# A decoder layer on one core: x turned by DMA, weights turned by the host, all four blocks of exponentials added on GpSimd, the residual on VectorE

## The chip, the cores and the metric

The kernel runs on one core of a Trainium2 chip. Its time is the device time of one execution in microseconds (us); the profile and the trace come from one profiled execution. TensorE (PE) multiplies, VectorE (DVE) and ScalarE (ACT) read TensorE's results from PSUM, GpSimd (POOL) works on SBUF alone, and SyncE (SP) issues all DMAs here. Each engine works through its own list of instructions in order and waits at semaphores.

## The reference

The layer has three parts, each on a layer norm of x, with x of 16 x 512 x 1024. Only the first is changed:

```python
q = x @ Wq.T; k = x @ Wk.T; v = x @ Wv.T          # x: the layer norm of the layer's input
scores = einsum('bsqhd,bthd->bqhst', qh, kh) * scale   # 4 x 8 query heads of 32, 8 heads of k and v
probs = softmax(scores, axis=-1)
a_dot = einsum('bqhst,bthd->bsqhd', probs, vh)
sigma_q = elu(q)
a_mem = sigma_q @ memory / (sigma_q @ memory_norm)
w = sigmoid(memory_weight)
x = x + a_dot * (1 - w) + a_mem * w
```

Behind it come a gated long convolution with a filter `k` (the conv phase) and a quantised product with a weight matrix (the last phase).

## The kernel before

`filter_phase` splits the convolution's filter into halves and stores them. `attention_phase` then takes the 16 batch entries ("batches" here) one after the other; the first and the last are written out, the 14 between run in a loop on every engine (`loop_first_last`). All fp32 operands of the projections are split into two fp16 halves ("hi" and "lo"), and a product is made of three.

Before the first batch, 12 row blocks of the weights come in by DMA, TensorE turns them (L347), ACT writes the high half (L538) and VectorE the low one (L624). Then VectorE makes the statistics of x (L632 to L637) and normalises it in place (L641), TensorE turns it into one of three PSUM banks (`misc`, L360), ACT and VectorE split it (L542, L645).

A batch begins with 12 projection stages (`PROJ`: two of the keys, eight of the queries, two of the values) of 24 matmuls each. The halves of keys and queries are put in place by DMAs (L264). Then come eight head groups `g` of four heads, each in four steps `t`, one for each 128 keys. In a step TensorE makes the scores of 4 heads (L468), ACT their exponentials (L589), into `base` for t = 0 and in turn into the two blocks of `probs` for t = 1 to 3; TensorE sums the values weighted by them (`weighted`, L480). For the row maxima of group g + 2 it multiplies in the other orientation (L388) and VectorE takes the maxima (L667). GpSimd adds the blocks of t = 1 and 2 to `base` (L327), two instructions each. The sums of the exponentials are made by TensorE with a matrix of ones (`summed`, L491): one pass over the block of t = 3 and one over `base`, at t = 0 of the next group. VectorE copies them (L704), TensorE turns them and the weighted values (L414, L419), VectorE takes the reciprocal (L693), scales it by 1 - w (L695) and multiplies (L699), and GpSimd adds the result to the residual `xres` (L298).

In groups 3 and 4 VectorE also makes the next batch's statistics and normalises it, one row block of 128 in each step; from group 5 on TensorE turns it, 1/8 of its columns at a time (`XT_AT`). An exponential waits until its block of `probs` was added and multiplied, or, for t = 3, summed:

```python
if back % 3 == 2:
    act.wait_ge(filled, sum_end if g > 0 else b * FILLS + ND - TAIL)
else:
    act.wait_ge(av_tick, b * 32 + 4 * (back // 3) + back % 3 + 2)
    act.wait_ge(added, b * 32 + 4 * (back // 3) + 2 * (back % 3) + 2)
```

Of the kernel before, what the change touches and what calls it, by code (L numbers as in the profile page):

```python
# [4 lines left out]
P = 128  # L5
# [3 lines left out]
ALU = mybir.AluOpType  # L9
# [80 lines left out]
def fill_plan(has_next):  # L90
# [9 lines left out]
    for g in range(NG):  # L100
        for t in range(NS):
            if t == 1 and g + 1 < NG:
                n += 1
                at["rows", g + 1] = n
            n += 4 * (g + 2 < NG)
            n += g == NG - 1
            at["am3"] = n
            if has_next and (g, t) in XT_AT:
                n += 1
                at["xt"] = n  # L110
            n += (t == 0 and g > 0) + 2 * (t == 3 and g > 0)
            at["out", g - 1] = n
# [4 lines left out]

XT_AT = {(5, 3): 0, (6, 0): 1, (6, 1): 2, (6, 2): 3, (6, 3): 4, (7, 0): 5, (7, 1): 6, (7, 2): 7}


def attention_phase(nc, x, Wq, Wk, Wv, memory, memory_norm, memory_weight, ident, k_pad, toeplitz, toe_done, x1, nb):

    with ExitStack() as ctx:
# [21 lines left out]
        rsum = sb("a_rsum", [P, 2, 4 * NS])  # L145
        mixed = sb("a_mixed", [P, S])
# [11 lines left out]
        cell = sb("a_cell", [P, 1])  # L158
        mhalf = sb("a_mhalf", [P, NS])
# [8 lines left out]
        w_in = [sem(f"a_w_in{i}") for i in range(4)]  # L168
        w_done = sem("a_w_done")
        xin_in = sem("a_xin_in")  # L170
# [7 lines left out]
        hi_done = sem("a_hi_done")  # L178
        eq_done = sem("a_eq_done")
# [14 lines left out]
        w_filled = sem("a_w_filled")  # L194
        w_hi_done = sem("a_w_hi_done")
# [4 lines left out]
        quot_step = sem("a_quot_step")  # L200

        AT = fill_plan(True)
        FILLS = -(-AT["all"] // 3) * 3
        SKIP = FILLS - AT["all"]
        TAIL = 2 + SKIP
        HIS = 2 + 8 + 8
        N_W = E_ALL // P
# [7 lines left out]
        def w_rows(n):  # L215
            if n < ND:
                return Wq[n * P:(n + 1) * P, :]
            if n < ND + 2:
                return Wk[(n - ND) * P:(n - ND + 1) * P, :]
            return Wv[(n - ND - 2) * P:(n - ND - 1) * P, :]  # L220
# [6 lines left out]
        def _(sp):  # L227
            sp.dma_start(mixw[:, 0:1], memory_weight.rearrange("(a n) -> a n", a=1).to_broadcast([P, 1])).then_inc(const_in, 16)
            for c in range(2):
                sp.dma_start(mem[:, c, 0:DKV], memory[c * P:(c + 1) * P, :]).then_inc(const_in, 16)  # L230
                sp.dma_start(mem[:, c, DKV:DKV + 1], memory_norm[c * P:(c + 1) * P, :]).then_inc(const_in, 16)
            sp.dma_start(xin[:, :, :], x[0].rearrange("(t p) d -> p t d", p=P)).then_inc(xin_in, 16)

            for n in range(N_W):
                wait(sp, w_done, 2 * (n - 3))
                sp.dma_start(xres[:, n % 4, :], w_rows(n)).then_inc(w_in[n % 4], 16)
            for h in range(TOE_AHEAD):
                copy_toeplitz(sp, k_pad, toeplitz, toe_done, h)
            sp.wait_ge(w_done, 2 * N_W)

            def batch(b, has_prev, has_next):
                if has_next:

                    sp.wait_ge(filled, b * FILLS + ND - (FILLS - AT["xt"]) if has_prev else ND)
                    sp.dma_start(xin[:, :, :], x[b + 1].rearrange("(t p) d -> p t d", p=P)).then_inc(xin_in, 16)
# [4 lines left out]
                for n in range(5):  # L250
                    if n == 1:
                        if has_prev:
                            sp.wait_ge(x1_out, 16 * b)
                        sp.dma_start(xres[:, :, :], x[b].rearrange("(t p) d -> p t d", p=P)).then_inc(xres_in, 16)
# [10 lines left out]
                for g in range(NG):  # L265
                    sp.wait_ge(freed, b * FILLS + ND + fill_plan(has_next)["rows", g])
# [1415 lines left out]
```

## Time and profile before

| | us |
|---|---|
| median of 3 runs (lowest, highest) | 6946.67 (6938.26, 6955.93) |
| profiled execution: its time, its span | 6938.26, 6936.4 |
| first projection matmul | 75.88 |
| one batch of the loop | 215.03 |
| end of the attention phase, about | 3540 |
| TensorE, VectorE, ACT, GpSimd busy over the span | 6660.1, 5333.8, 2873.1, 3511.7 |

The numbers of the last row stand for the whole kernel; what a change in one stage is worth is read from that stage. Busy times of TensorE include the modelled ends of pipelined matmuls.

### The profile page before, as it was taken

How to read it: one execution, taken by the hardware profiler on the slowest of the kernel's cores; microseconds unless marked ns; L12 is line 12 of the kernel's file. 1: busy time of each engine (PE TensorE's matmuls, PEld its weight loads, DVE VectorE, ACT ScalarE, POOL GpSimd, SP SyncE). 2: the span in 40 equal slices, each digit the busy share in tenths (PEclk: the TensorE clock that was granted, in tenths of full speed). 3: DMA queues.
4: the chain of work that ended last, by engine and by line, in shares of the span. 5: the costliest groups of instructions: out<-in, count | busy, mean ns of one | idle time of the engine just before them, and what ended most of it. 6: DMA issues, size and time to landing. Idle time of an engine off the chain costs nothing. (4 is left out here: it accounts for less than half of the span.)

```text
span 6936.4 us, 104541 instructions
## 1 busy us (share of the span) xinstructions
PE 6660.1 (96%) x34660; PEld 3037.5 (44%) x34660; DVE 5333.8 (77%) x7167; ACT 2873.1 (41%) x3779; POOL 3511.7 (51%) x1882
## 2 busy tenths in 40 slices
PE   6999999999999999999979999999999999999899
PEld 4334443344433444334434444444444444444344
DVE  4677556675566755677579999999999999999788
ACT  2443334433344333443344444444444444444211
POOL 0554334543355433554457666666766666676100
PEclk9999999999999999999989999999999999999999
DMA  3101111011110111101122222222222222222577
GB/s 115 51 23 48 60 60 51 23 48 60 60 51 23 48 60 60 51 23 48 48 66 81 79 73 82 83 83 79 81 79 75 79 83 83 79 81 71 142 184 174
DMA packets 276431, 493.67 MB, mean 71 GB/s; under 512 B 96400, under 2 KB 191120, under 8 KB 275920
## 3 DMA queue, kind: packets, MB, share of 16 engines
q1 hardware_dynamic: 275920, 486.79, 23.4%
q8 instruction: 329, 5.39, 0.3%
q14 instruction: 182, 1.49, 0.1%
HBM read 305.30 MB, written 147.29 MB: 65 GB/s over the span
## 5 line engine op out<-in xcount | busy, mean ns | idle before, releaser
L327 POOL TENSOR_TENSOR a_base<-a_base,a_probs 128x1024 f32<-128x1024 f32 x512 | 1203.4, 2382 | 695.4 <-ACT a_probs L589 695.4
L1018 POOL TENSOR_TENSOR c_z<-c_z 128x1024 f32<-128x1024 f32 (+1 forms) x512 | 1096.6, 2142 | 845.3 <-DVE c_z L1293 825.1
L667 DVE TENSOR_REDUCE a_max<-a_ps 128x1 f32<-128x512 f32 x2048 | 1317.5, 683 | 175.0 <-PE a_ps L388 172.1
L1081 PE MATMUL c_y<-c_u_hi,c_toe 128*128 128x512 f16 x3584 | 1359.6, 379 | 6.7 <-DVE c_z L1293 4.7
L1082 PE MATMUL c_y<-c_u_lo,c_toe 128*128 128x512 f16 x3584 | 1359.3, 379 | 0.0
L1083 PE MATMUL c_y<-c_u_hi,c_toe 128*128 128x512 f16 x3584 | 1359.1, 379 | 0.0
L589 ACT ACTIVATE a_probs<-a_score 128x1024 f32<-128x1024 f32 x768 | 784.9, 1024 | 516.2 <-PE a_score L468 480.1
L1293 DVE TENSOR_TENSOR c_z<-c_y,c_cT 128x512 f32<-128x512 f32 x1024 | 678.9, 681 | 178.0 <-PE c_y L1083 172.6
L388 PE MATMUL a_ps<-a_ks,a_qs 96*128 96x512 f16 x2048 | 727.8, 387 | 77.6 <-DVE a_max L667 70.5
L1172 ACT ACTIVATE c_u_hi<-c_u 128x1024 f16<-128x1024 f32 x512 | 539.9, 1055 | 599.2 <-DVE c_u L1267 589.8
L1285 DVE TENSOR_TENSOR c_u_lo<-c_u,c_u_hi 128x1024 f16<-128x1024 f32 x512 | 760.4, 1495 | 3.0 <-ACT c_u_hi L1172 3.0
L1267 DVE TENSOR_TENSOR c_u<-c_bv,c_cT 128x1024 f32<-128x1024 f32 x512 | 611.0, 1214 | 40.3 <-PE c_bv L1060 40.3
L468 PE MATMUL a_score<-a_qs,a_ks 97*128 97x512 f16 x2048 | 620.0, 384 | 10.4 <-DVE a_v L730 9.8
L313 POOL TENSOR_TENSOR a_sq<-a_eq,a_rq 128x512 f32<-128x512 f32 x128 | 161.8, 1264 | 882.7 <-DVE a_eq L727 882.7
L723 DVE SCALAR_TENSOR_TENSOR a_qk_lo<-a_score,a_qk_hi 128x512 f16<-128x512 f32 x160 | 110.6, 691 | 616.1 <-ACT a_rq L565 389.6
L365 PE MATMUL a_score<-a_xT_hi,a_w_hi 128*128 128x512 f16 x1280 | 495.5, 387 | 49.6 <-issue 47.2
L1081 PEld LDWEIGHTS c_y<-c_u_hi,c_toe 128*128 128x128 f16 x3584 | 350.8, 98 | 429.2 <-issue 22.8
L1083 PEld LDWEIGHTS c_y<-c_u_hi,c_toe 128*128 128x128 f16 x3584 | 350.9, 98 | 423.6 <-issue 1.4
L1082 PEld LDWEIGHTS c_y<-c_u_lo,c_toe 128*128 128x128 f16 x3584 | 350.9, 98 | 421.6 <-issue 22.0
L560 ACT ACTIVATE a_qk_hi<-a_score 128x512 f16<-128x512 f32 x160 | 95.5, 597 | 1002.2 <-PE a_score L367 997.1
L388 PEld LDWEIGHTS a_ps<-a_ks,a_qs 96*128 96x128 f16 x2048 | 198.8, 97 | 693.3 <-DVE a_max L667 480.4
L366 PE MATMUL a_score<-a_xT_lo,a_w_hi 128*128 128x512 f16 x1280 | 494.3, 386 | 0.0
(149 smaller groups left out, 10427.2 us busy)
## 6 DMA issues: line engine op xcount, KB each, us to landing
c_toe<-toeplitz_halves SPq DMA_DIRECT2D x64, 704.0 KB, 5.7
a_xin<-in_x SPq DMA_DIRECT2D x16, 2048.0 KB, 7.8
a_xres<-in_x SPq DMA_DIRECT2D x16, 2048.0 KB, 8.2
a_qs<-a_qk_hi SPq DMA_DIRECT2D x512, 64.0 KB, 2.0
x_rows<-a_xres SPq DMA_DIRECT2D x16, 2048.0 KB, 6.8
c_xr<-x_rows SPq DMA_DIRECT2D x64, 512.0 KB, 7.3
c_cT<-in_ctx_T SPq DMA_DIRECT2D x64, 512.0 KB, 3.7
c_cr<-in_ctx SPq DMA_DIRECT2D x64, 512.0 KB, 5.1
```

Source lines behind the costliest of these rows:

```text
L327: nc.gpsimd.tensor_tensor(base[:, g % 2, heads, :], base[:, g % 2, heads, :], block_of(g, t)[:, heads, :], ALU.add).then_inc(added, 1)
L388: nc.tensor.matmul(bank[:, :], qs[0:3 * DH, 4 * g + chunk, c * P:(c + 1) * P], ks[0:3 * DH, (g % 2) * 4 + chunk, :], start=True, stop=True ...
L468: m = nc.tensor.matmul(score[pair][:, i, :], ks[0:3 * DH + 1, (g % 2) * 4 + j, t * P:(t + 1) * P], qs[0:3 * DH + 1, 4 * g + j, :], start=T ...
L589: nc.scalar.activation(block_of(g, t)[:, 2 * pair:2 * pair + 2, :], score[pair][:, :, :], ACT.Exp, scale=DH ** -0.5 / (QK_S * QK_S)).then_ ...
L667: nc.vector.reduce_max(maxima[:, g % 2, chunk, c:c + 1], bank[:, :], AX_X).then_inc(freed, 1)
L1018: nc.gpsimd.tensor_tensor(zz[:, :, 0:width], zz[:, :, 0:width], zz[:, :, width:2 * width], ALU.add).then_inc(tree_step, 1)
L1081: nc.tensor.matmul(out[:, :], w_hi, hi[:, cols], start=first, stop=False, skip_group_check=True)
L1082: nc.tensor.matmul(out[:, :], w_hi, lo[:, cols], start=False, stop=False, skip_group_check=True)
L1083: return nc.tensor.matmul(out[:, :], w_lo, hi[:, cols], start=False, stop=True, skip_group_check=True)
L1267: nc.vector.tensor_tensor(u[:, slot(q, name), :].rearrange("p (b i j) -> p b i j", i=HX, j=HX), bankV[:, at // 4, at % 4 * P:(at % 4 + 1) ...
L1285: nc.vector.tensor_tensor(lo, u[:, slot(q, name), :], hi, ALU.subtract).then_inc(lo_done, 1)
L1293: nc.vector.tensor_tensor(z[:, g % 2, place % 4, :].rearrange("p (e j) -> p e j", j=HX), src[:, :].rearrange("p (e j) -> p e j", j=HX), cT ...
```

## The change

Six things change, all in the attention phase and ahead of it.

1. The weights are given turned (`W_T`) and come in as six chunks of 256 columns, each 128 x 8 x 256, into space that is used later (`xres`, `probs`, `base`). ACT and VectorE split a chunk from SBUF; two chunks before the first batch, four in its first stages. TensorE turns no weights.
2. x is split before it is turned: ACT and VectorE make the halves from the normalised rows in SBUF, 128 x 1024 at a time (`xn_hi`, `xn_lo`; `XN_AT` says in which steps), and SyncE turns each half with a DMA transpose (`turn`). TensorE turns no x.
3. GpSimd adds the blocks of t = 1, 2 and 3, six instructions a group. One pass of ones over `base` is left, at t = 2 of the next group (`SUM_AT`); for group 7 it follows the next batch's first key.
4. The scaling by 1 - w moves into the copy of the values, and VectorE adds the result to `xres`; `mixed` now shares the space of `eq`.
5. `filter_phase` goes: GpSimd splits the filter before the first batch. The first Toeplitz copies are issued in the last batch.
6. SyncE's loop over the batches is written out.

```diff
+SUM_AT = 2
+ADDS = 6
+XN_AT = {(5, 2): 0, (6, 0): 1, (6, 2): 2, (7, 0): 3}
+CHUNKS = [4, 0, 1, 2, 3, 5]
...
         @block.sync
+            def load_rows(b):
+                for st in range(NS):
+                    sp.dma_start(xin[:, st, :], x[b, st * P:(st + 1) * P, :]).then_inc(xin_in[st], 16)
+            def turn(n, halves, st):
+                for part, half in enumerate((xT_hi, xT_lo)):
+                    sp.wait_ge((xn_hi_done, xn_lo_done)[part], n * NS + st + 1)
+                    sp.dma_start_transpose(half[:, :, st * P:(st + 1) * P], halves[:, part, :]).then_inc(xT_in, 16)
+            load_rows(0)
...
+            for n in range(len(CHUNKS)):
+                sp.dma_start(w_raw(n), W_rows[:, :, w_columns(n)]).then_inc(w_in[n], 16)
...
+            for st in range(NS):
+                turn(0, first_halves(st), st)
...
                 for g in range(NG):
-                    sp.wait_ge(freed, b * FILLS + ND + fill_plan(has_next)["rows", g])
+                    if g == 7 and has_next:
+                        sp.wait_ge(pr_filled, (b + 1) * 12)
+                        turn(b + 1, xs, 0)
+                        turn(b + 1, xs, 1)
+                    sp.wait_ge(freed, b * FILLS + AT["rows", g])
                     sp.dma_start(qs[3 * DH:3 * DH + 1, 4 * g:4 * g + 4, :], mrow[:, g % 2, :]).then_inc(ms_in[g % 2], 16)
+                    if g == 7 and has_next:
+                        turn(b + 1, xs, 2)
+                        turn(b + 1, xs, 3)
+                    if not has_next and 2 <= g < 2 + TOE_AHEAD:
+                        copy_toeplitz(sp, k_pad, toeplitz, toe_done, g - 2)
...
         @block.gpsimd
                 for g in range(NG):
-                    if g > 1:
-                        add_mixed(g - 2, b * FILLS + ND + at["out", g - 2])
-                    for t in (1, 2):
+                    for t in (1, 2, 3):
...
         @block.tensor
-                pe.wait_ge(hi_done, (b + 1) * 8 + b * 10)
-                pe.wait_ge(freed, b * FILLS + ND - TAIL if has_prev else ND)
+                pe.wait_ge(xT_in, 32 * NS * (b + 1))
+                def summed(n, slot, f):
+                    bank = fill(f)
+                    pe.wait_ge(added, ADDS * (n + 1))
+                    for j in range(4):
+                        m = nc.tensor.matmul(bank[DH * j:DH * j + DH, :], ones[:, :], base[:, slot, j, :], start=True, stop=True)
+                    m.then_inc(filled, 1)
...
                     if stage == "k0" and has_prev:
-                        out_transposes(b * NG - 1, b * FILLS + ND - TAIL, Count(b * FILLS + ND - TAIL, ND - TAIL), 1 + SKIP)
+                        summed(b * NG - 1, 1, Count(b * FILLS - TAIL, -TAIL))
+                    if stage == "k1" and has_prev:
+                        out_transposes(b * NG - 1, b * FILLS - TAIL + 1, Count(b * FILLS - TAIL + 1, 1 - TAIL), 1 + SKIP)
...
         @block.scalar
+            def xn_hi(n, halves, st):
+                act.wait_ge(norm_done, n * NS + st + 1)
+                if halves is xs:
+                    act.wait_ge(xT_in, 32 * (n * NS + st))
+                nc.scalar.activation(halves[:, 0, :], xin[:, st, :], ACT.Copy, scale=XN_S).then_inc(xn_hi_done, 1)
...
-                            if back % 3 == 2:
-                                act.wait_ge(filled, sum_end if g > 0 else b * FILLS + ND - TAIL)
-                            else:
-                                act.wait_ge(av_tick, b * 32 + 4 * (back // 3) + back % 3 + 2)
-                                act.wait_ge(added, b * 32 + 4 * (back // 3) + 2 * (back % 3) + 2)
+                            act.wait_ge(av_tick, b * 32 + 4 * (back // 3) + back % 3 + 2)
+                            act.wait_ge(added, ADDS * (b * NG + back // 3) + 2 * (back % 3) + 2)
...
         @block.vector
+            def xn_lo(n, halves, st):
+                dve.wait_ge(xn_hi_done, n * NS + st + 1)
+                nc.vector.scalar_tensor_tensor(out=halves[:, 1, :], in0=xin[:, st, :], scalar=XN_S, in1=halves[:, 0, :],
+                                               op0=ALU.mult, op1=ALU.subtract).then_inc(xn_lo_done, 1)
...
-                    nc.vector.tensor_scalar(rsum[:, 1, :], rsum[:, 0, :], mixw[:, 4:5], None, ALU.mult).then_inc(quot_step, 1)
...
+                    part = xres[:, :, g * P:(g + 1) * P]
+                    nc.vector.tensor_tensor(part, part, mixed.rearrange("p (s e) -> p s e", s=NS), ALU.add).then_inc(x1_done, 1)
```

How the order moves is seen at three places. First GpSimd's list of the first batch, whose groups are written out: `a_sq` is the elu, `a_base<-a_base,a_probs` the additions, `a_xres<-a_xres,a_mixed` the residual. Before:

```order
L313 TENSOR_TENSOR a_sq<-a_eq,a_rq 128x512 x8
L327 TENSOR_TENSOR a_base<-a_base,a_probs 128x1024 x8
L298 TENSOR_TENSOR a_xres<-a_xres,a_mixed 128x4x128
L327 TENSOR_TENSOR a_base<-a_base,a_probs 128x1024 x4
L298 TENSOR_TENSOR a_xres<-a_xres,a_mixed 128x4x128
L327 TENSOR_TENSOR a_base<-a_base,a_probs 128x1024 x4
L289 TENSOR_TENSOR a_rstd<-a_veps,a_mhalf 128x4
```

Now, from the filter's last instruction on:

```order
L343 TENSOR_TENSOR a_qs<-a_sq,a_qs 64x1920
L355 TENSOR_TENSOR a_sq<-a_eq,a_rq 128x512 x8
L367 TENSOR_TENSOR a_base<-a_base,a_probs 128x1024 x24
L332 TENSOR_TENSOR a_rstd<-a_veps,a_mhalf 128x4
L367 TENSOR_TENSOR a_base<-a_base,a_probs 128x1024 x24
```

Six additions stand in each group, and the residuals are gone from this list.

Second VectorE in groups 5 and 6 of the first batch, from the rows that go out for group 6 (`a_mrow`) to those for group 7; `a_xT_lo` and `a_xs` are the low halves of the next x. Before:

```order
L688 TENSOR_SCALAR a_mrow<-a_ps 16x128
L667 TENSOR_REDUCE a_max<-a_ps 128x1 x12
L645 SCALAR_TENSOR_TENSOR a_xT_lo<-a_ps,a_xT_hi 128x512
L693 RECIPROCAL a_rsum<-a_ps 128x16
L695 TENSOR_SCALAR a_rsum<-a_rsum,a_mixw 128x16
L699 TENSOR_TENSOR a_mixed<-a_ps,a_rsum 128x512
L645 SCALAR_TENSOR_TENSOR a_xT_lo<-a_ps,a_xT_hi 128x512
L704 COPY a_sumT<-a_ps 128x512
L688 TENSOR_SCALAR a_mrow<-a_ps 16x128
```

Now:

```order
L704 TENSOR_SCALAR a_mrow<-a_ps 16x128
L683 TENSOR_REDUCE a_max<-a_ps 128x1 x8
L659 SCALAR_TENSOR_TENSOR a_xs<-a_xin,a_xs 128x1024
L723 COPY a_sumT<-a_ps 128x512
L683 TENSOR_REDUCE a_max<-a_ps 128x1 x4
L709 RECIPROCAL a_rsum<-a_ps 128x16
L715 TENSOR_TENSOR a_eq<-a_ps,a_rsum 128x512
L719 TENSOR_TENSOR a_xres<-a_xres,a_eq 128x4x128
L659 SCALAR_TENSOR_TENSOR a_xs<-a_xin,a_xs 128x1024
L704 TENSOR_SCALAR a_mrow<-a_ps 16x128
```

The low halves read SBUF and are twice as long, the copy of the sums comes before the last maxima, and the residual stands where the scaling stood, behind the product.

Third TensorE at the loop's end, where group 7 is followed by the next batch's first key (L54 is the loop's branch). Before:

```order
L414 MATMUL a_ps<-ident,a_sumT 128x4 x4
L39 REGISTER_ALU
L419 MATMUL a_ps<-ident,a_oT 128x128 x4
L474 REGISTER_ALU
L480 MATMUL a_ps<-a_probs,a_v 32x512 x4
L39 REGISTER_ALU
L491 MATMUL a_ps<-a_probs,a_ones 32x512 x4
L489 REGISTER_ALU
L491 MATMUL a_ps<-a_base,a_ones 32x512 x4
L54 REGISTER_ALU
L54 COMPARE_AND_BRANCH
L365 MATMUL a_score<-a_xT_hi,a_w_hi 128x512
```

Now:

```order
L438 MATMUL a_ps<-ident,a_sumT 128x4 x4
L443 MATMUL a_ps<-ident,a_oT 128x128 x4
L502 REGISTER_ALU
L508 MATMUL a_ps<-a_probs,a_v 32x512 x4
L54 REGISTER_ALU
L54 COMPARE_AND_BRANCH
L387 MATMUL a_score<-a_xT_hi,a_w_hi 128x512
```

Both passes of ones have left this place; the one that is left stands at the loop's beginning, behind the first key.

## Rows read from the trace of the kernel before

**Rows 1.** The page, its first line and part 1 (busy, share, instructions).

```profile
span 6936.4 us, 104541 instructions
...
PE 6660.1 (96%) x34660; PEld 3037.5 (44%) x34660; DVE 5333.8 (77%) x7167; ACT 2873.1 (41%) x3779; POOL 3511.7 (51%) x1882
```

**Rows 2.** Windows of one batch: length, busy of each engine, clock, DMA.

```profile
601.75:615.54 13.79, 13.79 (x84) 3.88 (x83) 11.02 (x18) 8.68 (x9) 9.30 (x4) 1.00 0.01 2
615.54:631.10 15.56, 15.36 (x96) 5.20 (x95) 12.92 (x21) 8.67 (x9) 10.57 (x6) 1.00 0.01 1
...
646.64:664.67 18.03, 16.09 (x96) 5.20 (x95) 16.73 (x35) 8.68 (x9) 11.57 (x6) 1.00 0.01 2
664.67:682.42 17.75, 15.61 (x96) 5.19 (x95) 15.91 (x24) 8.68 (x9) 11.44 (x5) 1.00 0.00 1
...
697.59:711.95 14.36, 13.88 (x98) 6.16 (x97) 6.31 (x11) 10.45 (x13) 10.59 (x6) 1.00 0.01 2
...
sum 215.03, PE 204.88 PEld 90.52 DVE 138.91 ACT 87.02 POOL 96.56; mean PE 18.63 PEld 8.23 DVE 12.63 ACT 7.91 POOL 8.78
```

**Rows 3.** Waits in the same batch: waiter, releaser, total us, times, longest.

```profile
PEld a_ps L388 <- DVE a_max L667: 29.1, 42, 2.2
...
ACT a_probs L589 <- POOL a_base L327: 2.2, 6, 0.7
```

**Rows 4.** Timeline of TensorE, the batch's end: start, us, instruction, idle before.

```profile
726.73 0.39 PE L365 MATMUL a_score<-a_xT_hi,a_w_hi 128*128 128x512 f16 x1 [3.06 <-issue]
```

**Rows 5.** Windows of TensorE: length, busy, granted clock, DMA.

```profile
3572.00:3576.00 4.00, 1.68 (x4) 0.70 0.00 0
727.50:731.00 3.50, 3.50 (x11) 0.53 0.01 2
```

**Rows 6.** Timeline of TensorE before the first batch.

```profile
67.81 0.45 PE L360 MATMUL a_ps<-ident,a_xin 128*128 128x128 f32 x1 [11.52 <-DVE a_xin L641]
...
75.88 0.58 PE L365 MATMUL a_score<-a_xT_hi,a_w_hi 128*128 128x512 f16 x1 [1.50 <-DVE a_xT_lo L645]
```

**Rows 7.** Windows at the start, columns as in rows 2 (last: GB/s).

```profile
16.00:25.00 9.00, 0.00 (x0) 0.00 (x0) 0.47 (x3) 0.20 (x1) 1.04 (x1) 1.00 0.95 352
```

**Rows 8.** Line L1488, the last phase's DMA transposes of 128 x 1024.

```profile
DMA to landing us min/median/max: 3.1/3.4/4.2
```

**Rows 9.** Line L1285, conv phase: duration ns min/median/max.

```profile
L1285 DVE TENSOR_TENSOR c_u_lo<-c_u,c_u_hi x512: 1205/1212/3001, 3560.3 to 6411.2; 128x1024 f16<-128x1024 f32 x171
```

**Rows 10.** Timeline of TensorE in groups 1 and 6 of this batch.

```profile
627.00 1.06 PE L491 MATMUL a_ps<-a_probs,a_ones 128*32 128x512 f32 x8 [0.20 <-DVE a_max L667]
...
628.74 0.38 PE L405 MATMUL a_ps<-ident,a_max 128*16 128x128 f32 x2
...
697.74 0.60 PE L360 MATMUL a_ps<-ident,a_xin 128*128 128x128 f32 x4
698.18 0.38 PE L468 MATMUL a_score<-a_qs,a_ks 97*128 97x512 f16 x1
```

**Rows 11.** Timeline of GpSimd: the additions of group 5.

```profile
682.42 9.28 POOL L327 TENSOR_TENSOR a_base<-a_base,a_probs 128x1024 f32<-128x1024 f32 x4 [4.00 <-ACT a_probs L589]
```

**Rows 12.** Timeline of VectorE: scaling in groups 1 and 3, normalising in group 4.

```profile
623.69 1.18 DVE L695 TENSOR_SCALAR a_rsum<-a_rsum,a_mixw 128x16 f32<-128x16 f32 x1
...
658.21 0.23 DVE L695 TENSOR_SCALAR a_rsum<-a_rsum,a_mixw 128x16 f32<-128x16 f32 x1
...
669.89 2.75 DVE L641 TENSOR_SCALAR a_xin<-a_xin,a_mv,a_rstd 128x1024 f32<-128x1024 f32 x1
```

**Rows 13.** Groups by shape on GpSimd, 3712.3:3713.5 (L1285 runs) and 3721:3723.3 (none).

```profile
L1018 POOL TENSOR_TENSOR c_z<-c_z 128x512 f32<-128x512 f32 x1 | 2.1, 2143 | 0.1
...
L1018 POOL TENSOR_TENSOR c_z<-c_z 128x512 f32<-128x512 f32 x1 | 1.3, 1282 | 0.1
```

**Rows 14.** The page, part 5: the exponentials (busy, mean ns, idle before).

```profile
L589 ACT ACTIVATE a_probs<-a_score 128x1024 f32<-128x1024 f32 x768 | 784.9, 1024 | 516.2 <-PE a_score L468 480.1
```

**Rows 15.** Waits of SyncE over the whole trace.

```profile
SPq L267 <- DVE a_mrow L688: 1609.6, 112, 18.8
```

More of the change, by code:

```diff
@@ L231, in _ @@
[L231 to L239, printed above, removed]
+                sp.dma_start(mem[:, c, 0:DKV], memory[c * P:(c + 1) * P, :]).then_inc(mem_in, 16)
@@ new lines, in _, with store @@
+                sp.dma_start(mem[:, c, DKV:DKV + 1], memory_norm[c * P:(c + 1) * P, :]).then_inc(mem_in, 16)
+            for st in range(NS):
+                turn(0, first_halves(st), st)
+            for part, half in enumerate((k_hi, k_lo)):
+                sp.wait_ge(k_step, 3 + part)
+                sp.dma_start(k_pad[:, part, :], half).then_inc(k_out, 16)
+            sp.wait_ge(k_out, 32)
+            def store(b, mixes):
+                sp.wait_ge(x1_done, mixes)
+                sp.dma_start(x1[b].rearrange("(t p) d -> p t d", p=P), xres[:, :, :]).then_inc(x1_out, 16)
@@ L338, in _ @@
         def _(pe):
[L339 removed]
+            pe.wait_ge(const_in, 16 * 2)
+            pe.wait_ge(mem_in, 16 * 4)
             pe.wait_ge(ready, 3)
[L342 to L349 removed]
             def fill(f):
@@ L355, in fill @@
                 return misc[(f.start + f.n - 1) % 3]
-            def xn_transposes(f, kk):
-                bank = fill(f)
-                for st in range(NS):
-                    m = nc.tensor.transpose(bank[:, st * P:(st + 1) * P], xin[:, st, kk * P:(kk + 1) * P], ident[:, :])
-                m.then_inc(filled, 1)
             def three(out, lhs_hi, lhs_lo, rhs_hi, rhs_lo, first, last):
@@ L440, in batch @@
                     bank = proj_bank()
+                    if not has_prev and at % 2 == 0:
+                        pe.wait_ge(w_done, at // 2 + 1)
                     for n in range(2 * ND):
@@ L482, in weighted @@
                     m.then_inc(av_tick, 1)
-                def summed(g):
-                    bank = fill(f)
-                    for src, first in ((block_of(g, 3), True), (base[:, g % 2, :, :], False)):
-                        if not first:
-                            pe.wait_ge(added, b * 32 + 4 * g + 4)
-                        for j in range(4):
-                            m = nc.tensor.matmul(bank[DH * j:DH * j + DH, :], ones[:, :], src[:, j, :], start=first, stop=not first)
-                    m.then_inc(filled, 1)
                 for g in range(NG):
@@ L1659 @@
     for name in _INS:
-        a = np.asarray(inputs[name.removesuffix("_T")])
+        if name == "L0_attn_W_T":
+            a = np.concatenate([np.asarray(inputs[f"L0_attn_W{part}"]) for part in "qkv"]).T
+        else:
+            a = np.asarray(inputs[name.removesuffix("_T")])
         if name == "fside_S2_0":
```

267 lines of the change are left out of this document (113 added, 154 removed).

## The prediction

> **What bounds the kernel now.** I read the page first for the whole: TensorE is busy 96% of the span of 6936.4 us [rows 1]. Only the attention phase changes, up to about 3540 us, so I then cut one steady batch of it into head groups with the table of windows [rows 2]; each stretch there begins where GpSimd's first addition of a group begins. The reader should compare the busy times of one stretch with its length. In the stretch of group 1 (15.56 us) TensorE is busy 15.36, VectorE 12.92, GpSimd 10.57: TensorE is the bound. In those of groups 3 and 4 (18.03 and 17.75 us) VectorE is busy 16.73 and 15.91 and TensorE less than the stretch: there VectorE is the bound, since it also takes the next batch's statistics and normalises it. Group 6 (14.36 us) is TensorE again. A batch takes 215.03 us, and 14 of the 16 run in one loop. The table of waits for that batch says that the engines are already tied together: weight loads of the maxima's products wait 29.1 us for VectorE's maxima, and exponentials wait 2.2 us for GpSimd's additions [rows 3]. At a batch's end TensorE stands still for 3.06 us, and after it the granted clock is 0.53 (nearly all at 1.2 GHz) for 3.5 us [rows 4, 5]. Before the first batch there are 75.88 us in which no projection runs [rows 6].
>
> **The change, part by part.** All terms are against the profiled execution, 6938.26 us; the median of the three runs, 6946.67, is 8.4 us above it.
>
> *The start.* The 96 weight transposes go, and with them the order weights, then statistics, then transposes. What stays in line is x, the statistics and normalising (the 11.52 us for which TensorE waits ahead of its first transpose of x [rows 6]), then splitting and the DMA transposes. Loads of x and weights, 2.1 and 6.3 MB, now go out at once. At the 352 GB/s that loads reached in the old start [rows 7] they take 24 us; their pieces are smaller here (1 KB instead of 4 KB rows of the weights), so I keep 200 GB/s, 42 us, as the other end. The transposes stand behind them in the one queue and land 3.4 us after their issue by the transposes of the last phase [rows 8]. The engines' own chain ends near 30 us (x there at 8 or so, 11.5, four low halves and two weight chunks at 1.2 us per 1024 columns [rows 9]). So the first projection starts between 30 and 46 us. I take 36: **-40 us** (-30 to -46). The weights' other four chunks are split inside the first projections, on ACT and VectorE, which have room there.
>
> *Groups 0 to 2.* The two passes of ones take 1.74 us (627.00 to 628.74 [rows 10]); one is left, 0.87. GpSimd gets six additions a group in place of four. Four took 9.28 us [rows 11], so six take 13.92. VectorE gets the residual, an addition of 128x512 with two SBUF inputs, and loses the scaling of the sums, which took 1.18 us in a steady group although it has only 16 columns [rows 12].
>
> Here a price is hidden. The scaling took that long, and normalising took 2.75 us, because each began while GpSimd was adding [rows 12]. In the next phase VectorE's 128x1024 subtraction with two SBUF inputs takes 1.212 us as a rule and up to 3.0, and a GpSimd addition of 128x512 takes 2.143 us in place of 1.282 where such a subtraction is in front of it [rows 9, 13]. So each blocks the other: VectorE waits for the rest of the running addition (0 to 2.3 us, half of it, 1.15, on the mean when GpSimd never rests), and GpSimd's next addition is then 0.86 us late for 1024 columns, for 512 I take 0.4 (0 to 0.86). The Trainium skill's "SBUF — State Buffer", section "Who interferes with whom", says the same: a VectorE instruction with two SBUF inputs and a GpSimd one that reads SBUF exclude each other for a whole instruction. By that rule the change moves onto VectorE just what collides, and fills GpSimd; these rows agree with it, only that GpSimd is not late by the whole subtraction. By the rule alone it would be late by 1.2 and 0.6 us, groups 5 to 7 below would take 2.0 us more, and the sum be 30 us higher.
>
> So a steady group needs on TensorE 15.56 - 0.87 = 14.7 us, on GpSimd 13.92 + 0.4 = 14.3, on VectorE 12.92 - 1.18 + 0.6 + 1.15 = 13.5. TensorE still decides, by little: -0.9 in groups 1 and 2. Group 0 loses its whole pass (the sums that it held move to group 1): -1.7. GpSimd falls behind there, but `probs` has two blocks, which lets it be some 2 us late. Together **-3.4 us** (0 to -4).
>
> *Groups 3 and 4.* VectorE is the bound. Two residuals at 0.6 + 1.15, less two scalings, which here met no addition (0.23 each [rows 12]), are +3.0. The normalising will meet additions more often than once: +1. Against it VectorE idled 1.3 and 1.8 us in these stretches [rows 2], and TensorE's part of them gets shorter: of these 3.1 I give back 1.8. **+2.2 us** (0 to +6).
>
> *Groups 5 to 7 and the next batch's first key.* The 32 transposes of x go. A bank of four took 0.44 us (697.74 to 698.18 [rows 10]), so eight free 3.5 us of TensorE. But GpSimd is the bound now: group 5 takes 13.92 + 0.4 + two low halves of x at 0.86 each = 16.0, group 6 as much, group 7 14.3, together 46.3 us. The last exponentials may start when the addition of two blocks earlier is done, 36.7 us after group 5's first addition; two of them at 1.02 [rows 14] and eight products (0.87, as one pass of ones) make 39.6. TensorE then goes back to its loop's start, and I keep the 3.06 us for that, since the last matmul of the old loop had also ended before: 42.7. Before it was 726.73 - 682.42 = 44.3 [rows 4, 11]. The last pass of ones now follows this key: +0.87; it needs GpSimd's end at 46.3 us and comes at about 49, so the wait is covered by the key's own 24 matmuls. **-0.7 us** (+4 to -6; -5 more if nothing blocks). The DMA transposes land 3.4 us after issue, a group ahead of their use, and cost nothing; without that cover each late one would hold ACT at the next high half, and with it the exponentials.
>
> *What else moves.* SyncE gets 8 transposes a batch and its loop written out; it waits 1609.6 us for maxima rows in the old trace [rows 15], so there is room. The residual's end, and so the store of x1, stays where it was, after the second key. The filter's preparation goes to GpSimd before it has work, the Toeplitz copies to the last batch, between row transfers: 0. In the last batch nothing is transposed before or after; its longer additions cost about what the short pass saves: 0.
>
> **Sum.** A batch: -3.4 + 2.2 - 0.7 = -1.9; 15 of them -28. With the start -68: 6938 - 68 = 6870, and about 6880 as a median.
>
> **The rivals.**
> *Nothing blocks.* If GpSimd's additions slip in between, groups 5 to 7 take 41.8 us, 4.5 less, and groups 3 and 4 stay: -8.6 a batch, 6938 - 40 - 129 = 6769; half of that, 6830, is more likely. Against it: every collision that I found in rows 12 and 13 cost its price.
> *The three engines add up.* At 14.7, 14.3 and 13.5 us none has slack; VectorE's wait holds back the maxima's banks, TensorE the exponentials, these GpSimd. If the steady groups gain nothing and the rest stands, a batch is +1.5 and the time 6938 - 40 + 22 = 6920, median 6928.
> *GpSimd becomes the bound in all eight groups (the other side).* Place: `added`, on which exponentials and the pass of ones wait. Price: seven residuals a batch that each cost the path 1.15 + 0.6, with no relief elsewhere, +12, less 5 of TensorE's shorter passes: +7 a batch, 6938 - 40 + 105 = 7003. It decides from +2.7 a batch on, where the start is used up, that is when additions take 15.1 us a group in place of 14.3.
> *The clock.* In groups 6 and 7 TensorE will work about 11.7 of 16 us. After the idle batch end the clock was half, and where it was busy 1.68 of 4 us the granted clock was 0.70 [rows 5]. Below about 0.75 TensorE would need the 16 us itself, and at half clock some 5 us more in each of the two groups: +10 a batch, 7048. "TensorE: Matmul & The Clock Gate" of the Trainium skill, Part 1, says that the slow clock is the default and activity lifts it; no row shows a batch with this little work.
> *The start gives nothing.* If the transposes wait for more than I think, 46 us: 6 to 10 us less, 6890.
>
> **How the numbers follow.** My forecast 0.45 (its own range 6845 to 6925); less blocking, 6780 to 6845, 0.18; no gain in the groups, 6920 to 6960, 0.20; GpSimd or the clock, 6960 to 7050, 0.12; a weak start alone, 0.05. A measurement of this kernel tells some 0.3%, 21 us, from no change: faster is under 6926. That holds for the first two cases, the last, and a third of the third: 0.75; same 0.13; slower 0.12. The range 6805 to 6955 leaves out some 0.07 below, of the second case, and the 0.12 above.
>
> **What the profile will show.** First projection matmul near 36 us. Additions six in a row at 2.32, up to 3.2 behind a low half. The residual 0.6 to 3 us, by where it falls. Stretches: groups 1 and 2 14.7, 3 and 4 together 38, 5 and 6 16.0. Exponentials in groups 6 and 7 waiting for additions, not for TensorE. The batch end still idle near 3 us. Wrong would be: a batch over 217 us; a first matmul past 50; ACT waiting at the high halves for transposes; a granted clock under 0.8 in groups 6 and 7.

## The result: slower by 3.7%, and the profile after

The changed kernel takes 7206.33 us (median of 4 runs, 7203.43 to 7212.8), the kernel before 6946.39 in the same comparison: ratio 1.0373, 95% interval 1.0357 to 1.0389. The prediction, 6880 with 6805 to 6955, was wrong in sign and size. The page, first line and part 1, answers to [rows 1]:

```profile
span 7201.6 us, 101282 instructions
...
PE 6669.8 (93%) x33028; PEld 2950.8 (41%) x33028; DVE 5594.8 (78%) x7081; ACT 2858.9 (40%) x3697; POOL 4018.7 (56%) x2015
```

TensorE has 1632 matmuls fewer and is busy 10 us longer. The windows of one batch, cut as in [rows 2] at GpSimd's first addition of each group, show where:

```profile
606.65:620.54 13.89, 13.64 (x74) 3.95 (x72) 11.71 (x20) 9.63 (x10) 13.89 (x6) 1.00 0.01 2
620.54:640.30 19.76, 15.10 (x80) 4.43 (x80) 16.13 (x19) 7.74 (x9) 13.92 (x7) 0.88 0.01 1
640.30:656.48 16.18, 15.77 (x88) 5.20 (x87) 13.47 (x24) 8.68 (x9) 14.41 (x6) 0.93 0.00 0
656.48:677.50 21.02, 17.28 (x87) 4.94 (x86) 19.24 (x37) 8.68 (x9) 14.95 (x7) 0.90 0.01 2
677.50:699.97 22.47, 19.72 (x88) 6.36 (x87) 19.33 (x24) 8.68 (x9) 14.84 (x7) 0.79 0.00 1
699.97:718.60 18.63, 15.94 (x84) 4.95 (x83) 14.68 (x17) 10.62 (x12) 14.90 (x6) 0.91 0.15 29
718.60:735.06 16.46, 14.72 (x91) 5.60 (x91) 8.51 (x14) 11.04 (x12) 16.46 (x7) 1.00 0.53 89
...
sum 237.68, PE 212.33 PEld 87.81 DVE 156.12 ACT 86.30 POOL 127.84; mean PE 26.54 PEld 10.98 DVE 19.51 ACT 10.79 POOL 15.98
```

This batch takes 22.65 us more than that of [rows 2]; over the 15 batches that have a successor it is 19.2 us. TensorE stands still for 25.4 us of it (before 10.2), and its granted clock falls to 0.79 to 0.93 in the groups behind a stall. GpSimd is busy without a pause in the stretches of groups 0 and 6, and rests 6 to 8 us in those of 1, 3 and 4, so it isn't the bound everywhere. The timeline of VectorE from that batch, groups 1, 3, 4 and 7 (L719 is the residual, L655 the normalising):

```profile
629.25 5.76 DVE L719 TENSOR_TENSOR a_xres<-a_xres,a_eq 128x512 f32<-128x512 f32 x1
...
671.52 0.69 DVE L719 TENSOR_TENSOR a_xres<-a_xres,a_eq 128x512 f32<-128x512 f32 x1
...
685.15 2.76 DVE L655 TENSOR_SCALAR a_xin<-a_xin,a_mv,a_rstd 128x1024 f32<-128x1024 f32 x1
...
742.07 2.83 DVE L719 TENSOR_TENSOR a_xres<-a_xres,a_eq 128x512 f32<-128x512 f32 x1
```

A residual that meets no addition takes 0.69 us. That of group 0 takes 5.76, and ends 635.01, 0.55 us after the third of the additions that stand in the first row here (GpSimd); it sat out two whole ones. TensorE meanwhile has no free bank for the maxima (second row), and its granted clock, 1.00 up to 634.40, is 0.60 from there to 640.30 and 0.50, which is 1.2 GHz, from 636 to 642 (third block):

```profile
627.51 6.95 POOL L367 TENSOR_TENSOR a_base<-a_base,a_probs 128x1024 f32<-128x1024 f32 x3
```

```profile
635.67 0.61 PE L404 MATMUL a_ps<-a_ks,a_qs 96*128 96x512 f16 x1 [4.66 <-DVE a_max L683]
```

```profile
629.00:634.40 5.40, 2.01 (x13) 0.44 (x12) 5.37 (x2) 2.54 (x3) 5.40 (x3) 1.00 0.00 0
634.40:640.30 5.90, 4.63 (x15) 0.90 (x16) 3.80 (x7) 1.02 (x1) 0.06 (x1) 0.60 0.01 3
636.00:642.00 6.00, 6.00 (x19) 1.40 (x19) 2.89 (x6) 1.40 (x2) 1.70 (x1) 0.50 0.01 3
```

At the batch's end, SyncE's queue of the changed kernel and then of the kernel before; the first products of the next keys are at 745.65 and at 726.73 [rows 4]:

```profile
763.50 0.38 SPq L275 DMA_DIRECT2D x_rows<-a_xres  x1
763.92 2.09 SPq L302 DMA_DIRECT2D a_ks<-a_qk_hi  x2
```

```profile
738.14 0.41 SPq L272 DMA_DIRECT2D x_rows<-a_xres  x1
741.61 2.05 SPq L264 DMA_DIRECT2D a_ks<-a_qk_hi  x2
```

The store of x1 went out 11.4 us behind the first key, and now goes 17.9 us behind it; the copies of the halves of keys and queries stand behind it in that queue, and TensorE waits for them at the first maxima of the fifth query:

```profile
787.04 0.61 PE L404 MATMUL a_ps<-a_ks,a_qs 96*128 96x512 f16 x1 [3.28 <-DMA a_qs<-a_qk_hi]
```

In all batches that wait is 51.2 us; before, it was 4.3 us, once (total us, times, longest; now, then before):

```profile
PE a_ps L404 <- DMA a_qs<-a_qk_hi: 51.2, 14, 4.3
PE a_ps L388 <- DMA a_qs<-a_qk_hi: 4.3, 1, 4.3
```

The start did about what was forecast; the first projection matmul:

```profile
40.85 0.58 PE L387 MATMUL a_score<-a_xT_hi,a_w_hi 128*128 128x512 f16 x1 [40.85 <-DMA a_xT_lo<-a_qs]
```

### The profile page after: what moved, and what is told of

It is laid out like the page before. It is cut to its first block and busy times, and to the rows that moved or that the text cites. A ratio compares the mean times of both kernels' runs of the same rounds, so it can differ in the third digit from the quotient of the medians.

```text
span 7201.6 us, 101282 instructions
## 1 busy us (share of the span) xinstructions
PE 6669.8 (93%) x33028; PEld 2950.8 (41%) x33028; DVE 5594.8 (78%) x7081; ACT 2858.9 (40%) x3697; POOL 4018.7 (56%) x2015
## 5 line engine op out<-in xcount | busy, mean ns | idle before, releaser
L367 POOL TENSOR_TENSOR a_base<-a_base,a_probs 128x1024 f32<-128x1024 f32 x768 | 1858.4, 2455 | 635.6 <-ACT a_probs L607 412.2
L607 ACT ACTIVATE a_probs<-a_score 128x1024 f32<-128x1024 f32 x768 | 779.5, 1024 | 683.7 <-PE a_score L496 600.6
L404 PE MATMUL a_ps<-a_ks,a_qs 96*128 96x512 f16 x2048 | 762.6, 398 | 282.8 <-DVE a_max L683 174.9
L496 PE MATMUL a_score<-a_qs,a_ks 97*128 97x512 f16 x2048 | 658.9, 405 | 13.3 <-DVE a_v L751 10.7
```

Of the source, the lines that this page charges most:

```text
L367: nc.gpsimd.tensor_tensor(base[:, g % 2, heads, :], base[:, g % 2, heads, :], block_of(g, t)[:, heads, :], ALU.add).then_inc(added, 1)
L404: nc.tensor.matmul(bank[:, :], qs[0:3 * DH, 4 * g + chunk, c * P:(c + 1) * P], ks[0:3 * DH, (g % 2) * 4 + chunk, :], start=True, stop=True ...
L496: m = nc.tensor.matmul(score[pair][:, i, :], ks[0:3 * DH + 1, (g % 2) * 4 + j, t * P:(t + 1) * P], qs[0:3 * DH + 1, 4 * g + j, :], start=T ...
L607: nc.scalar.activation(block_of(g, t)[:, 2 * pair:2 * pair + 2, :], score[pair][:, :, :], ACT.Exp, scale=DH ** -0.5 / (QK_S * QK_S)).then_ ...
```

## The experiments

Theory A: VectorE's instructions that collide with GpSimd's additions cost the batch, each at its place. Theory B: GpSimd has too much work with six additions. Theory C: x by DMA costs by itself. Theory D, which came up with e3: the late store does. The table goes from the first exponential of a group's t = 0 to that of the next group's, in us, as means over the 15 batches that have a successor; the last stretch is group 7, the batch's end and the next projections. They come from the profiled execution, whose time lies within 15 us of the median in the table, but for e1, whose profiled execution took 7115 us. Ratios are to the kernel before, with their intervals.

| | g0 | g1 | g2 | g3 | g4 | g5 | g6 | g7, end | batch | time | ratio |
|---|---|---|---|---|---|---|---|---|---|---|---|
| before | 11.3 | 15.2 | 15.5 | 17.6 | 18.7 | 16.8 | 13.7 | 107.5 | 216.3 | 6946 | |
| changed | 11.3 | 14.8 | 21.7 | 17.5 | 23.2 | 20.3 | 16.2 | 110.6 | 235.5 | 7206 | 1.037 (1.036-1.039) |
| e1 | 11.3 | 14.8 | 14.8 | 16.7 | 25.6 | 19.2 | 15.6 | 112.2 | 230.2 | 7090 | 1.022 (1.019-1.024) |
| e2 | 11.3 | 15.2 | 15.3 | 17.3 | 19.5 | 19.6 | 14.1 | 110.1 | 222.4 | 6991 | 1.008 (1.005-1.010) |
| e3 | 11.3 | 15.2 | 15.2 | 17.6 | 18.5 | 20.3 | 14.2 | 111.7 | 224.0 | 7005 | 1.009 (1.006-1.012) |
| e4 | 11.3 | 14.8 | 14.8 | 16.7 | 23.0 | 20.9 | 15.6 | 109.7 | 226.8 | 7064 | 1.018 (1.016-1.021) |
| e5 | 11.3 | 15.2 | 15.2 | 17.4 | 19.6 | 19.7 | 14.1 | 104.3 | 217.1 | 6910 | 0.996 (0.994-0.997) |
| e6 | 11.3 | 14.8 | 15.0 | 16.7 | 19.2 | 17.3 | 15.0 | 109.8 | 219.1 | 6958 | 1.002 (1.001-1.004) |
| e7 | 11.3 | 14.8 | 22.1 | 17.2 | 19.7 | 18.4 | 15.5 | 110.8 | 229.7 | 7105 | 1.024 (1.021-1.027) |
| e8 | 11.3 | 15.2 | 15.2 | 17.4 | 16.4 | 18.6 | 14.1 | 104.6 | 212.9 | 6847 | 0.987 (0.984-0.990) |
| e9 | 11.3 | 15.2 | 15.2 | 17.3 | 16.5 | 15.0 | 15.1 | 108.5 | 214.1 | 6867 | 0.991 (0.989-0.993) |
| e10 | 11.3 | 15.2 | 15.2 | 17.3 | 16.5 | 19.0 | 14.3 | 116.1 | 224.9 | 7025 | 1.013 (1.012-1.015) |
| e11 | 11.3 | 14.8 | 23.6 | 16.9 | 21.1 | 17.3 | 15.1 | 110.8 | 230.9 | 7137 | 1.030 (1.027-1.032) |
| e12 | 11.3 | 15.2 | 15.2 | 17.3 | 16.5 | 15.0 | 12.8 | 105.3 | 208.7 | 6782 | 0.978 (0.976-0.980) |
| e16 | 11.3 | 14.8 | 14.8 | 16.7 | 19.8 | 14.6 | 15.4 | 109.2 | 216.6 | 6895 | 0.993 (0.990-0.995) |

**e1, residual on GpSimd**, ahead of a group's additions.

```diff
-                    nc.vector.tensor_tensor(part, part, mixed..., ALU.add).then_inc(x1_done, 1)
+                    if g > 1:
+                        add_mixed(g - 2, b * FILLS + AT["out", g - 2])
```

> The changed kernel with the residual back on GpSimd, six additions a group kept. Theory A (VectorE's instruction with two SBUF inputs has to wait for GpSimd's running additions, and the residual is the worst of them: 5.76 us in group 0 of every batch, 1 to 2.8 us in others, in place of 0.69): the stretch of 22.4 us between the exponentials of t = 0 of groups 2 and 3 falls back to 15 to 16, the batch from 237.7 to about 228, the time to about 7060. Rival B (GpSimd simply has too much work with six additions a group): 1.27 us more a group on GpSimd make it worse, about 7210 to 7300.

Group 2's 6.9 us are gone although GpSimd has more to do: A, against B. Group 4 grows by 2.5.

**e2, four additions and two passes.** `for t in (1, 2)`, a pass over the block of t = 3 and one over `base` at t = 0 of the next group.

> The changed kernel with four additions a group in place of six, and two passes of ones on TensorE, residual still on VectorE. Theory A: GpSimd rests some 5 us in each group, the residual and the normalising meet an addition less often, and no VectorE instruction stays behind a run for more than one addition: batch 214 to 220, time 6880 to 6960. Rival B: the same, since GpSimd has 9.3 us of work a group: 6880 to 6920. If the additions are not to blame at all, but x by DMA or the residual, it stays above 7100.

The groups up to 4 are within 0.9 us of the kernel before, the residual takes 0.83 us on the mean (1.98 in the changed kernel), but 6991 is above the range: groups 5, 6 and the end keep 5.8 us.

**e3, both undone.**

> Both undone: four additions, two passes of ones, residual on GpSimd; the start, x by DMA, and the scaling in the copy of the values stay. Theory A: batch near the 215.0 of the kernel before or a little under (no transposes on TensorE, no scaling on VectorE), the start 35 us earlier: 6870 to 6910. Rival C (x by DMA costs the batch something by itself): above 6940.

7005 is C's side of it: with the start 35 us earlier, the batches lose 7.7 us each in group 5 and behind. The store stands late here too, and TensorE's waits for the copies sum to 59.6 us in 15 batches; hence theory D.

**e4, residual from PSUM.** The product goes back into its bank, so the addition has one operand in SBUF.

```diff
-                    nc.vector.tensor_tensor(mixed..., bank..., rsum..., ALU.mult).then_inc(freed, step)
+                    nc.vector.tensor_tensor(heads, heads, rsum..., ALU.mult).then_inc(prod_done, 1)
...
+                    nc.vector.tensor_tensor(part, bank[:, :]..., part, ALU.add).then_inc(freed, step)
```

> The changed kernel with the product of values and reciprocals written back into its PSUM bank, so that the residual on VectorE reads one operand from PSUM and one from SBUF; six additions kept. Theory A (only two SBUF inputs collide with GpSimd): the residual takes about 0.7 us everywhere, the stretch of 22.4 us falls to 15 to 16, the batch to 225 to 229, the time to 7020 to 7080, with VectorE's work the same. Rival B (too much work on GpSimd, or on VectorE): no change, 7180 to 7220.

The residual's line, all of its 128 (duration in ns, min/median/max):

```profile
L715 DVE TENSOR_TENSOR a_xres<-a_ps,a_xres x128: 690/691/692, 157.4 to 3657.3; 128x512 f32<-128x512 f32 x128
```

The same VectorE work never waits, and the batch is 8.7 us shorter: the collision, not the load, was the cost.

**e5, the batch's end as before**, on e3: the two passes of group 7 at the loop's end, its transposes behind the first key.

```diff
-                    if stage == "k0" and has_prev:
-                        summed(b * NG - 1, ...)
-                    if stage == "k1" and has_prev:
+                    if stage == "k0" and has_prev:
                         out_transposes(...)
...
+                summed(b * NG + NG - 1, 1, f)
```

> The kernel with both undone (four additions, two passes of ones, residual on GpSimd), and now also the batch's end as in the kernel before: the passes of ones for group 7 at the loop's end, its transposes and its product behind the first key in place of the second. Theory D (the store of x1 stands ahead of the copies of the key's halves in SyncE's queue, and comes some 6 us later; TensorE then waits 3.6 us at the first maxima): that wait is gone, the batch from 224.0 to about 219.5, the time from 7005 to about 6940. Rival C (x by DMA costs the 4 us there, through the transposes or the high and low halves): no change, 6990 to 7010.

The last stretch falls by 7.3 us, more than the wait itself, and the wait for the copies is gone. D, and not C; what is left of C is group 5.

**e6 and e7, normalising on ACT**, with the residual from PSUM and without.

```diff
-                nc.vector.tensor_scalar(xin[:, st, :], xin[:, st, :], mv..., rstd..., ALU.subtract, ALU.mult)
+                nc.scalar.activation(xin[:, st, :], xin[:, st, :], ACT.Identity, bias=shift..., scale=rstd...)
```

> The changed kernel with the residual read from PSUM and the normalising of the next x moved from VectorE to ACT (one Identity with scale and bias in the same steps of group 4; GpSimd makes minus mean times rstd); six additions. Theory A (VectorE's instruction, here two SBUF accesses at once in the fast mode, waits for GpSimd): the stretch of 23.0 us between groups 4 and 5 falls to 15 to 17, the batch from 226.8 to about 220, the time from 7064 to about 6960. Rival B (too much work on GpSimd): the stretch stays above 20 and the time above 7030.

> The changed kernel with only the normalising moved to ACT; residual still on VectorE from SBUF. If the two waits add up (theory A): stretch of group 4 down by 6 to 8, stretch of group 2 still near 21.7, time about 7100. If one wait only takes the place of the other: 7170 to 7210.

Both came as A has it, in the whole time; group 4 fell to 19.2 and 19.7 only, not to 15 to 17, and a small collision that stays there is shown with e16. From 7206, e4 alone takes 142 us off, e7 alone 101, both together 248: the two add up.

**e8, no collisions**: e5 with the residual from PSUM and the normalising on ACT.

> Four additions and two passes, the batch's end as before, the residual from PSUM on VectorE, the normalising on ACT. Theories A and D together: nothing collides with GpSimd but the low halves of x, the store is early, the start 35 us earlier: batch 213 to 217, time 6860 to 6910, faster than the kernel before. Rival C (x by DMA costs by itself): 6930 or more.

6847, faster than before by 1.3%, and a little better than forecast.

**e9, low halves one step later.** `XN_AT = {(5, 3): 0, (6, 1): 1, (6, 3): 2, (7, 1): 3}`.

> The kernel without collisions (four additions, the end as before, residual from PSUM, normalising on ACT), with the high and low halves of x one step later: (5, 3), (6, 1), (6, 3), (7, 1) in place of (5, 2), (6, 0), (6, 2), (7, 0), so that the first low half (2.56 us, half of it waiting for an addition) comes behind the last maxima of group 5 and not ahead of four of them. If that low half is what holds TensorE 2.1 us in group 5, the stretch of 18.6 us between groups 5 and 6 falls to 15 to 16, the batch from 212.9 to about 210, the time from 6847 to about 6800. If the last transposes then come too late for the next keys, the end grows from 104.6 and eats it: 6840 to 6900.

The second reading: group 5 gains 3.6 us, and group 6 and the end lose 4.8.

**e10, the store later**, e8 with one wait.

```diff
+                    sp.wait_ge(pr_freed, b * 12 + 3)
                     store(b - 1, b * FILLS)
```

> The kernel without collisions, with one wait added in SyncE's queue: the store of x1 waits until the first query is copied out too, as late (17 us behind the first key) as it is in the changed kernel, nothing else changed. Theory D (the copies of the keys' halves stand behind the store, and TensorE waits for them at the first maxima): the wait of TensorE for the copies comes back with 3 to 4 us a batch, the last stretch grows from 104.6 by 4 to 7, the time from 6847 to 6910 to 6950. If the end's cost came from elsewhere (the pass and the transposes between the keys' products): 6840 to 6860.

The store went out 19.4 us behind the first key (723.46 against 704.02), 1.6 later than in the changed kernel, so this prices D too high: 11.5 us in the last stretch. The waits, over the attention phase (us, times, longest):

```profile
ACT a_qk_hi L592 <- DMA a_ks<-a_qk_lo: 122.7, 15, 8.5
PE a_ps L411 <- DMA a_qs<-a_qk_hi: 100.0, 15, 7.6
```

D is shown: the store's place alone brings the wait back. Whether the copies lose by the queue's wait ahead of the store or by its 2 MB, this run does not separate.

**e11, additions halved**, on the changed kernel: 128x512, twelve a group.

> The changed kernel with each addition on GpSimd cut into two of 128x512, twelve a group in place of six; residual from SBUF on VectorE as in the changed kernel. If a blocked VectorE instruction gets in when the running addition ends, the residual's waits shrink to at most 1.3 us and that of group 0 to some 3 us (it now sits out more than two additions): the stretch of group 2 falls from 21.7 to 17 to 19, although GpSimd has 1.5 us more a group; time 7130 to 7230. If it gets in only when GpSimd's run ends: the residual of group 0 still takes over 5 us, time 7230 to 7300.

Neither reading held as a whole. The other residuals and the normalising (1.29 us on the mean, 1.99 in the changed kernel) get in sooner, groups 4 and 5 are 5.0 us shorter, and the time falls by 69 us; the residual of group 0 sits out five of the short additions and waits longer than before:

```profile
616.80 7.45 DVE L719 TENSOR_TENSOR a_xres<-a_xres,a_eq 128x512 f32<-128x512 f32 x1
```

**e12, low halves behind the maxima**: e8 with the high halves where they were and `XN_LO_AT = {(5, 3): 0, (6, 1): 1, (6, 2): 2, (7, 0): 3}`.

> The kernel without collisions, with the high halves of x where they were and the first three low halves moved behind the maxima: low halves in (5, 3), (6, 1), (6, 2), (7, 0), so that the last transposes come no later than before. If the first low half holds TensorE in group 5 and the later end of the run before came from the last transposes: the stretch between groups 5 and 6 falls from 18.6 to 15 to 16, the last stretch stays at 104.6, the time falls from 6847 to about 6800. If the low halves hold the groups wherever they stand: 6840 to 6870.

6782: the fastest kernel here, 2.2% below the kernel before. Its low halves still meet additions (2.06 us on the mean, 1.23 alone), but nothing waits behind them.

**e13, a probe**, e4 with a 128x2 addition of SBUF operands in each step, whose result is unused.

> The changed kernel with the residual read from PSUM, and in each of the 32 steps of a batch one small addition on VectorE with two SBUF inputs of 128x2 behind the maxima, whose result nothing reads: how long it takes is how long VectorE waits for GpSimd at that place. If a blocked instruction gets in when the running addition ends: 0.1 to 2.4 us at every place. If only the first one of a run of additions sits out several, because it is the first: one of over 2.4 us per run. If it hangs on the place (group 1, t = 3): over 4.6 us there and at most 2.4 elsewhere. The time is above 7064 by what the waits cost, 7080 to 7300.

```profile
L764 DVE TENSOR_TENSOR a_probe<-a_mixw x512: 140/1564/2327, 132.6 to 3939.6; 128x2 f32<-128x2 f32 x171
```

One addition at most, at every place, group 1 t = 3 included. The 512 probes, of 0.14 us each, cost 293 us (7357, one run).

**e14 and e15, why group 0's residual?** e14 adds each residual to the next group's columns (the sums go to other places). e15 puts a 128x1 addition on GpSimd ahead of the additions of t = 2 and t = 3. Both on the changed kernel, one run each.

> The changed kernel with the residual of group g added to the columns of group g + 1 (group 7 to those of group 0), which leaves out the right places and keeps the work and the order. If the addresses make the residual of group 0 sit out several additions: its 5.7 us move to group 7, and the stretch of group 2 falls from 21.7 to 15 to 18. If it is the place in the program: 5.7 us stay with group 0, time 7190 to 7220.

> The changed kernel with one more small instruction on GpSimd (128x1, two SBUF inputs) ahead of the additions of t = 2 and of t = 3 in each group. If GpSimd's direct hand-over from one addition to the next keeps VectorE out, a small instruction with its own start lets it in: the residual of group 0 takes at most 3 us in place of 5.76, the stretch of group 2 falls from 21.7 to about 17, time 7120 to 7170. If not: 5 us or more stay, time 7200 to 7260.

e14: 5.74 us stay with group 0, so it isn't the address (7177). e15: group 0's residual now takes 1.6 us, and that of group 1 sits out the run instead; the stretch that costs moves from group 2 (15.7) to group 3 (22.9), and the time hardly changes (7191):

```profile
637.34 5.37 DVE L724 TENSOR_TENSOR a_xres<-a_xres,a_eq 128x512 f32<-128x512 f32 x1
```

**e16, six additions on the best kernel**: e12 with one pass and six additions in groups 0 to 6.

```diff
-                    for t in (1, 2):
+                    for t in (1, 2, 3) if g < NG - 1 else (1, 2):
```

> The best kernel so far (low halves behind the maxima, no other collision, the end as before) with six additions and one pass of ones in groups 0 to 6, four and two passes in group 7. If six additions pay once nothing collides with them: groups 1 and 2 at 14.8 in place of 15.2, group 3 at 16.7 in place of 17.3, the rest as it is, 1.5 to 3 us a batch, the time from 6782 to 6740 to 6760. If GpSimd then becomes the bound in the groups where ACT and the low halves of x also have to wait for it (groups 4 to 6): the stretch of group 4 grows from 16.5 to 18 to 19 and the time is 6790 to 6850.

It came out on the side of the second reading, and slower still: groups 1, 2, 3 and 5 gain 0.4 to 0.6 us each, group 4 loses 3.3, group 6 2.6, the end 3.9. ACT's exponentials wait more for GpSimd, as the waits of 500:3300 say, in e12 and then in e16:

```profile
ACT a_probs L624 <- POOL a_base L375: 21.2, 68, 0.6
```

```profile
ACT a_probs L625 <- POOL a_base L375: 57.2, 46, 2.0
```

That is 2.8 us a batch, and none of it is in group 4. GpSimd is busy without a pause in groups 1 and 2, which gain, and in group 6 (15.72 us of 15.72 in the batch at 992), but in group 4 it rests 5.5 of 19.35 us. There a collision is left: with the normalising on ACT, VectorE negates the means in one instruction of 128x4 at the end of the statistics, and with six additions it takes 1.5 us longer in every batch but the first (in that batch it ends at 1051.91, an addition at 1051.89). The line in e12, then in e16 (ns, min/median/max):

```profile
L671 DVE TENSOR_SCALAR a_nmean<-a_mv x16: 169/170/172, 17.0 to 3113.2; 128x4 f32<-128x4 f32 x16
L672 DVE TENSOR_SCALAR a_nmean<-a_mv x16: 170/1670/1835, 17.1 to 3226.5; 128x4 f32<-128x4 f32 x16
```

The reciprocal of a group's sums stands behind it, and TensorE waits for that (first row here, e16; total us, times, longest). In the end TensorE stops once more at the second product of the next batch's first key, with no release in the profile (second row); e12 has neither wait:

```profile
PE a_ps L413 <- DVE a_rsum L727: 20.7, 15, 1.5
PE a_score L396 <- issue: 33.0, 13, 2.9
```

So e16 costs 7.9 us a batch with a collision and a stop that are not GpSimd's load. What six additions cost by their load alone is not shown; theory B is borne out in group 6 at most.

## Why the prediction was wrong

*The start* was right: 35.0 us in place of 40, inside 30 to 46.

*The additions and the collisions* were right in kind. Six additions take 13.9 us, and GpSimd is late by about what was forecast behind a low half (an addition of 3.33 us in place of 2.36) and a residual (2.79 to 2.83). VectorE's mean wait was right too: 1.29 us for a residual, against 1.15. The Trainium skill, "SBUF — State Buffer", section "Who interferes with whom", has the same pair of operands as the condition, and e4 agrees: with one operand in PSUM no residual of 128 waited.

*The step that failed* is the one that priced this wait: "Two residuals at 0.6 + 1.15" and "0 to 2.3 us, half of it". A mean is not what it costs. One residual a batch waits 5.1 us, longer than the bound of one addition that the prediction set, and the others 0 to 2.1; the 5.1 us hold back four maxima, these the banks of TensorE, this the next group's exponentials, and GpSimd then runs dry. Forecast for groups 0 to 2 were -3.4 us; measured in the batch shown, by the stretches of [rows 2], +4.9 (+4.8 over the 15 batches). Taking that one contest away with the others of the residual (e4) gives back 8.7 us a batch. The stretch of group 2 before, which that sum needs besides:

```profile
631.10:646.64 15.54, 15.33 (x96) 5.19 (x95) 14.19 (x25) 8.68 (x9) 10.55 (x5) 1.00 0.00 0
```

*Groups 3 and 4*: +2.2 was forecast, +7.7 measured (+5.2 over the 15 batches). The normalising took 1.99 us on the mean (1.28 before), 2.8 us for the four of a batch of the loop where "+1" stood in the sum, and the 1.8 us that were given back for VectorE's idle time weren't there. The busy us and mean ns of the normalising, before and now, and the line of the small instruction that ends the statistics, now:

```profile
L641 DVE TENSOR_SCALAR a_xin<-a_xin,a_mv,a_rstd 128x1024 f32<-128x1024 f32 x64 | 82.0, 1284 | 1.2 <-POOL a_rstd L289 1.2
L655 DVE TENSOR_SCALAR a_xin<-a_xin,a_mv,a_rstd 128x1024 f32<-128x1024 f32 x64 | 127.3, 1993 | 1.2 <-POOL a_rstd L332 1.2
L651 DVE TENSOR_SCALAR a_veps<-a_mv x16: 170/1674/1826, 17.0 to 3497.4; 128x4 f32<-128x4 f32 x16
```

That last one took 0.17 us in every batch before; its 1.5 us of waiting the sum left out, and no run takes it out by itself. Without the normalising on VectorE a batch is 5.8 (e7) to 7.7 us (e6 against e4) shorter.

*Groups 5 to 7 and the end*: -0.7 was forecast, +10.0 measured (+9.2 over the 15 batches). "The residual's end, and so the store of x1, stays where it was, after the second key" is wrong: moving the pass of ones behind the first key put the product of group 7 behind the second, and the store with it. e3 against e5 prices the two ends at 7.3 us, e10 shows the queue as the means. In group 5 the first low half stood ahead of four maxima, which the sum left out: 3.6 us (e8 against e12).

*The clock* was a rival, but placed in groups 6 and 7. On the mean of the 15 batches it is 0.94 in group 6, and lower behind the stalls, 0.85 in groups 1 and 5; in the batch shown it is 0.50 between 636 and 642 and 0.92 over the whole (before 0.99). TensorE's busy time rose by 7.5 us a batch although about 10.5 us of passes and transposes are gone (8 x 0.87 and 8 x 0.44, [rows 10]): some 18 us, by this estimate, are matmuls at 1.2 GHz, which a stall costs in addition to itself.

*The rivals.* "GpSimd becomes the bound in all eight groups", 7003, named the additions and residuals, but not the mechanism: groups 1 to 3 are at 14.8 to 16.7 us with six additions as soon as no residual collides (e1, e4), and only group 6 is shown longer with GpSimd busy all the time (e16). The total: -36.6 us up to the first exponential, +287.4 in 15 batches (19.2 each), +14.4 from the last batch's first exponential on, where TensorE waits 6.4 us for the last addition; together 265.2, the difference of the spans.

## What to carry to other kernels

Before work goes onto one of two engines that block each other, list each instruction that will meet the other's, and take an operand out of SBUF or the work to a third engine: that was worth 3.4% here (e6) at the same work. Price a wait at its place, by what stands behind the instruction and by the slow clock after the stall, not by its mean. And follow a moved step to its last DMA: a store that is 6.5 us late in a queue is paid by whoever waits for the copies behind it.

## What was not expected of the hardware

A blocked VectorE instruction may sit out GpSimd's additions until their run ends: 5.1 us (two whole ones and the rest of a third) in 16 of 16 batches, 6.8 us and five more with halved ones. Yet 512 small probes never waited above 2.33, e15 moved the event from group 0 to group 1, and e14 excludes the address. What decides it stays open. The Trainium skill, "SBUF — State Buffer", "Who interferes with whom", says that issue order decides who blocks; here two additions that started after the residual was issued went ahead of it, and the measurement decides.

An instruction of 16 or 4 columns waits as a long one does: 1.67 us in place of 0.17 for the 128x4 one that ends the statistics, in 15 of 16 batches.

Four additions and two passes of ones on TensorE beat six and one also with the residual and the normalising out of the way (6782 against 6895), though e16 is not free of collisions. The pass that is saved is worth 0.4 us a group in the steady groups, not the 0.87 that it takes.
